# A two-layer graph and expert kernel: x also loaded transposed, the tables of the slots made during the first row block, and a scalar chain with independent operations side by side

## Chip, cores and metric

The kernel runs on one core of one Trainium2 chip. The metric is device microseconds of one launch. Before the change the median of 3 runs is 378.17 us (376.89 to 378.90).

## What is computed

The reference has two parts over 4096 rows of 128 features. The graph part normalises x, multiplies by a 128x128 weight in hyperbolic space, adds a bias there, and multiplies by a 4096x4096 adjacency matrix; the expert part is a two-layer network in which each group of 64 rows uses one of 16 experts. Cut to what matters here:

```python
h = proj(mobius_matvec(weight, layernorm(x)))      # per row: norms, artanh, tanh of the row
h = proj(mobius_add(h, proj(expmap0(bias))))
x_tangent = logmap0(h)                             # a row factor times (x @ weight.T) + a row factor times bias
support = adj @ x_tangent                          # 4096x4096 by 4096x128
x = x + proj(expmap0(relu(logmap0(proj(expmap0(support))))))
out = x + ffn(layernorm(x), route_id)              # 64 groups of 64 rows, 16 experts, two layers
```

`logmap0` and its relatives reduce to numbers per row: x_tangent[t] = gain[t] * (x @ w.T)[t] + bias_gain[t] * bias. In the kernel these are row[20] and row[21], 128x32 tiles with one number for each of the 4096 rows.

## The kernel before, in words

The program is written per engine by hand, with semaphores; the order on each engine is the order of the code, there is no scheduler.

**Head.** SP (the DMA queue, L330) loads the route ids, the weight and bias, then x in four pieces of 512 KB (L337), small parameters, the first 7 units of adjacency of 512 KB (`unit`, a ring of 7) and one of 1 MB (`last`), and the experts' weights (`weff`, four times 2056 KB). TensorE turns each quad of x tiles (`transpose_quad`, L1004), ScalarE copies the turned quad out of PSUM (`copy_x`, L473), TensorE multiplies it by the weight (L1021), ScalarE copies the product to `xm` (L485), its mean column (L487), and its squares (L498 with a sum per tile for quads 0 to 3; L493 without a sum for quads 4 to 7, which VectorE sums at L762). VectorE meanwhile takes the 32 tile statistics (`stats_tile`, L643), most of them placed by `link` (L648) in the gaps of another chain: the tables of the slots (L661 to L717), which say which groups share an expert. Two small TensorE steps belong to them (L1027, L1032). After that VectorE aggregates the statistics (L734) and works through a long chain of 128x32 operations (L771 to L830) to row[20] and row[21]: a root by three Newton steps (`inverse_root`, L719), an artanh (`artanh`, L741, whose logarithms ScalarE makes), a second root, a tanh on ScalarE, the Moebius addition, a third root and a second artanh. `link` gives an operation a semaphore increment and makes the next one wait for it. The last operation, L830, signals `gains_ready`.

**Row blocks.** On `gains_ready` TensorE first runs 9 matmuls to warm up (`keep_warm`, L992), then the 8 row blocks of 512 rows. In block 0, ScalarE scales the tiles (L519), VectorE adds the bias term (`sum_quad`, L839) and signals `xt_sum` tile by tile, and TensorE multiplies each tile in full fp32 (L1079, L1070). Each ring unit used by TensorE (`first_used`) lets SP load the next (L361). ScalarE and VectorE also split x_tangent into a high and a low part (L529, L850). From block 1 on, ScalarE makes the high part of each adjacency unit (L525), VectorE the low part (L836), TensorE three matmuls per tile (L1091 to L1093).

**Experts.** A software pipeline over 40 slots at the end, which reads the tables of the slots.

Of the kernel before, what the change touches and what calls it, by code (L numbers as in the profile page):

```python
# [87 lines left out]
def build(nc, x, adj_t, w, bias, route, wi_t, bi, wr_t, ws_t, wo_t, bo, x2t_dram, out_t):  # L88
    with ExitStack() as ctx:
# [59 lines left out]
        with ExitStack() as early:  # L149
# [5 lines left out]
            sc = sb_early("sc", [P, 22, KT])  # L155
# [6 lines left out]
        row = [sc[:, n, :] for n in range(22)]  # L162
# [25 lines left out]
        mx_pair = [pairs[1 + n][:, :, 0:2 * (D + 1)].rearrange("p a (t d) -> p a t d", t=2) for n in range(2)]  # L188


        x_loaded = [sem(f"x_loaded{n}") for n in range(4)]
        w_loaded = sem("w_loaded")
# [15 lines left out]
        x_in_psum = sem("x_in_psum")  # L208
        x_turned = sem("x_turned")
# [3 lines left out]
        squares_summed = sem("squares_summed")  # L213
# [110 lines left out]
        SQUARES_ON_ACT = 4  # L324
# [6 lines left out]
        def _(sp):  # L331
            sp.dma_start(r_int[:, 0:GROUPS], route.rearrange("(a n) -> a n", a=1).to_broadcast([GROUPS, GROUPS])).then_inc(route_loaded, 16)
            sp.dma_start(r_int[:, GROUPS:GROUPS + 1], route.rearrange("(n a) -> n a", a=1)).then_inc(route_loaded, 16)
            sp.dma_start(w_sb, w).then_inc(w_loaded, 16)
            sp.dma_start(b_col[:, :], bias.rearrange("(p a) -> p a", a=1)).then_inc(w_loaded, 16)
            for n in range(4):
                sp.dma_start(xm[:, n * 8:(n + 1) * 8, :],  # L337
                             x.rearrange("(p t) d -> p t d", p=P)[:, n * 8:(n + 1) * 8, :]).then_inc(x_loaded[n], 16)
            sp.dma_start(b_bc[:, :], bias.rearrange("(a n) -> a n", a=1).to_broadcast([P, D])).then_inc(wload, 16)
# [128 lines left out]
        def _(act):  # L468
# [3 lines left out]
            def copy_x(g):  # L472
                act.wait_ge(x_in_psum, g + 1)  # L473
                if g >= 2:
                    act.wait_ge(mx_in_psum, g - 1)
                nc.scalar.activation(work[:, g % 2, :], bank[g % 2], ACT.Copy).then_inc(x_turned, 1)

            copy_x(0)
            for g in range(QUADS):
                if g + 1 < QUADS:  # L480
                    copy_x(g + 1)
                act.wait_ge(mx_in_psum, g + 1)
                mx = mx_pair[g % 2]
# [5 lines left out]
                if g >= SQUARES_ON_ACT:  # L489

                    if g >= SQUARES_ON_ACT + 2:
                        act.wait_ge(squares_summed, g - SQUARES_ON_ACT - 1)
# [139 lines left out]
        def _(dve):  # L632
            V = nc.vector
            chain, tile = [0], [0]

            def stats_tile():

                t = tile[0]
                if t == KT:
                    return  # L640
# [3 lines left out]
                tile[0] += 1  # L644

            def link(ins):

                chain[0] += 1  # L648
                ins.then_inc(dve_step, 1)
                stats_tile()  # L650
                dve.wait_ge(dve_step, chain[0])


            dve.wait_ge(w_loaded, 32)
            link(V.tensor_reduce(w_mean[:, :], w_sb, AX_X, ALU.add))
            link(V.tensor_scalar(w_mean[:, :], w_mean[:, :], 1.0 / D, None, ALU.mult))
            V.tensor_tensor(bsc[:, 0:1], b_col[:, :], b_col[:, :], ALU.mult)
            V.tensor_scalar(w_sb, w_sb, w_mean[:, :], None, ALU.subtract).then_inc(w_centred, 1)


            dve.wait_ge(route_loaded, 32)  # L661
            link(V.tensor_copy(r_f[:, :], r_int[:, :]))

            link(V.tensor_scalar(valid[:, :], r_f[:, :], 0.0, None, ALU.is_ge))
            link(V.scalar_tensor_tensor(out=valid[:, :], in0=r_f[:, :], scalar=float(EXPERTS - 1), in1=valid[:, :],
                                        op0=ALU.is_le, op1=ALU.mult))
            link(V.scalar_tensor_tensor(out=r_f[:, :], in0=r_f[:, :], scalar=-float(EXPERTS), in1=valid[:, :],
                                        op0=ALU.add, op1=ALU.mult))
            link(V.tensor_scalar(r_f[:, :], r_f[:, :], float(EXPERTS), None, ALU.add))
            own = r_f[:, GROUPS:GROUPS + 1]  # L670
            dve.wait_ge(consts_made, 3)
            V.tensor_scalar(rt[1], r_f[:, 0:GROUPS], own, None, ALU.is_gt)
            link(V.tensor_scalar(rt[0], r_f[:, 0:GROUPS], own, None, ALU.is_equal))
            V.tensor_tensor(rt[2], rt[0], later, ALU.mult)
            link(V.tensor_tensor(rt[3], rt[0], earlier, ALU.mult))

            link(V.tensor_reduce(rc[:, 0:1], rt[3], AX_X, ALU.add))
            link(V.tensor_copy(rci[:, 0:1], rc[:, 0:1]))
            link(V.tensor_scalar(rci[:, 1:2], rci[:, 0:1], 1, None, ALU.bitwise_and))
            link(V.tensor_copy(rc[:, 1:2], rci[:, 1:2]))  # L680
            link(V.tensor_scalar(rc[:, 2:3], rc[:, 1:2], -1.0, 1.0, ALU.mult, ALU.add))

# [521 lines left out]
```

## Time and profile before

| | us |
|---|---|
| median of 3 runs | 378.17 |
| the profiled execution's own time | 376.28 |
| its span in the trace | 374.8 |
| TensorE busy | 332.5 (89%) |
| VectorE busy | 272.2 (73%) |
| ScalarE busy | 236.5 (63%) |
| mean GB/s of DMA | 231 |

All times below are microseconds from the span's start. Busy shares are means over stages of different limits: what a change is worth is read from the stage that it lies in. PE is TensorE, DVE VectorE, ACT ScalarE, POOL GpSimd, SP the engine that issues most DMAs. A fp32 matmul stands as two instructions in the trace.

### The profile page before, as it was taken

The page shows a single profiled execution, that of the slowest core. Times are in us where ns is not written, and L with a number is a line of the kernel's source. Part 1 is how long each engine was busy: PE and PEld are TensorE (multiplying, and loading weights), DVE is VectorE, ACT ScalarE, POOL GpSimd, SP SyncE. Part 2 cuts the span into 40 slices and gives each one's busy share as a digit, 9 for nine tenths or more (in the row PEclk, how much of TensorE's full clock was granted, in tenths as well). Part 3 has the DMA queues.
Part 4 walks back from the last instruction along what each step waited for, and adds up shares of the span by engine and source line. Part 5 has one row for each costly group of instructions (what it writes and reads, how often), then busy time and mean ns, then how long its engine had stood idle before and what let it go on. Part 6 is the DMA issues. An engine that isn't in the chain of part 4 may idle for free.

```text
span 374.8 us, 6901 instructions
## 1 busy us (share of the span) xinstructions
PE 332.5 (89%) x1767; PEld 260.6 (70%) x1767; DVE 272.2 (73%) x683; ACT 236.5 (63%) x547; POOL 80.5 (21%) x130
## 2 busy tenths in 40 slices
PE   0970089999999999999999999998599999999996
PEld 0860054468688687786877868843499999999995
DVE  0898877247998889988889898946646666666671
ACT  1585185259787795886968959446355565556553
POOL 3000000001343212032120320221522433433310
PEclk9996579999999999999999999999989999999999
DMA  5999919899999999999999999440001111111111
GB/s 159 368 414 424 413 21 289 308 314 333 403 327 337 414 361 369 402 334 411 371 383 366 369 403 342 161 169 0 0 21 25 30 28 25 25 28 28 24 25 30
DMA packets 32549, 86.69 MB, mean 231 GB/s; under 512 B 14480, under 2 KB 14992, under 8 KB 30864
## 3 DMA queue, kind: packets, MB, share of 16 engines
q1 hardware_dynamic: 31408, 82.77, 60.5%
q0 software_dynamic: 1120, 3.67, 2.8%
q8 instruction: 9, 0.15, 0.2%
q14 instruction: 12, 0.10, 0.1%
HBM read 82.24 MB, written 4.19 MB: 231 GB/s over the span
## 4 chain that ended last, share of the span: by engine, by line
PE 80%; DVE 9%; issue 3%; ACT 3%; POOL 2%; DMA 1%; SPq 1%; POOLq 0%; DVEq 0%; ACTq 0%
PE banks L1127 22%; PE banks L1091 11%; PE banks L1093 11%; PE banks L1092 11%; PE banks L1070 7%; PE banks L1079 6%; PE banks L1138 5%; DMA xm<-x 1%; POOL ga L429 1%; DVE sc L739 1%; PE banks L996 1%; PE banks L1048 1%; PE banks L1114 1%; ACT adj_hi L525 1%; DVE adj_lo L836 1%
## 5 line engine op out<-in xcount | busy, mean ns | idle before, releaser
L836 DVE TENSOR_TENSOR adj_lo<-raw,adj_hi 128x1024 fp32r<-128x1024 f32 x98 | 116.6, 1228 | 30.2 <-ACT adj_hi L525 28.3
L525 ACT ACTIVATE adj_hi<-raw 128x1024 fp32r<-128x1024 f32 x98 | 102.5, 1065 | 40.9 <-DMA raw<-adj_t 28.3
L617 ACT ACTIVATE work<-banks,f_w 128x128 f32<-128x128 f32 x160 | 58.8, 368 | 45.5 <-PE banks L1127 36.3
L1091 PE MATMUL banks<-adj_hi,xt_hi 128*128 128x512 f32 x196 | 80.5, 411 | 0.4 <-DVE adj_lo L836 0.4
L1093 PE MATMUL banks<-adj_hi,xt_lo 128*128 128x512 f32 x196 | 76.5, 390 | 0.0
L1092 PE MATMUL banks<-adj_lo,xt_hi 128*128 128x512 f32 x196 | 76.3, 389 | 0.0
L940 DVE TENSOR_TENSOR f_w<-weff,ws 128x1028 f32<-128x1028 f32 x40 | 49.2, 1235 | 28.4 <-ACT work L617 27.9
L461 POOL COPY f_h<-raw 128x128 f32 x80 | 37.0, 492 | 62.1 <-PE banks L1127 56.4
L1127 PE MATMUL banks<-work,f_w 128*128 128x128 f32 x320 | 46.7, 290 | 0.9 <-ACT work L617 0.5
L1127 PE MATMUL banks<-f_h,f_w 128*128 128x128 f32 x320 | 43.2, 279 | 3.1 <-POOL f_h L461 3.1
L1127 PEld LDWEIGHTS banks<-work,f_w 128*128 128x128 f32 x320 | 39.1, 192 | 8.3 <-ACT work L617 8.3
L1091 PEld LDWEIGHTS banks<-adj_hi,xt_hi 128*128 128x128 f32 x196 | 36.8, 188 | 9.4 <-issue 2.0
L1092 PEld LDWEIGHTS banks<-adj_lo,xt_hi 128*128 128x128 f32 x196 | 36.9, 188 | 8.8 <-issue 1.7
L1127 PEld LDWEIGHTS banks<-f_h,f_w 128*128 128x128 f32 x320 | 39.8, 195 | 3.9 <-issue 3.9
L1093 PEld LDWEIGHTS banks<-adj_hi,xt_lo 128*128 128x128 f32 x196 | 36.8, 188 | 7.9
L429 POOL TENSOR_TENSOR ga<-ga,f_expo 128x8 f32<-128x8 f32 x8 | 14.2, 1775 | 88.0 <-DVE ga L870 88.0
L1070 PE MATMUL banks<-raw,xm 128*128 128x512 f32 x64 | 28.8, 592 | 0.0
L975 DVE SCALAR_TENSOR_TENSOR rl<-banks,bo_col,x2t 128x64 f32<-128x64 f32 x80 | 19.0, 278 | 12.0 <-PE banks L1138 11.0
L1138 PE MATMUL banks<-work,wo_sb 128*128 128x128 f32 x160 | 24.8, 279 | 0.5 <-ACT work L617 0.5
L1079 PE MATMUL banks<-raw,xm 128*128 128x512 f32 x56 | 24.2, 592 | 0.0
L435 POOL TENSOR_TENSOR rstd_b<-var_b,f_expo 128x4 f32<-128x4 f32 x8 | 12.1, 1511 | 54.0 <-DVE var_b L900 54.0
L996 PE MATMUL banks<-ones,ident 128*128 128x128 f32 x18 | 4.0, 418 | 21.0 <-DVE sc L830 21.0
(186 smaller groups left out, 351.0 us busy)
## 6 DMA issues: line engine op xcount, KB each, us to landing
raw<-adj_t SPq DMA_DIRECT2D x112, 512.0 KB, 6.4
weff<-wr_t SPq DMA_DIRECT2D x4, 2056.0 KB, 27.2
raw<-adj_t SPq DMA_DIRECT2D x8, 1024.0 KB, 8.2
out_t<-rl SPq DMA_DIRECT2D x80, 32.0 KB, 1.4
xr<-x POOLq DMA_DIRECT2D x8, 256.0 KB, 7.4
xm<-x SPq DMA_DIRECT2D x4, 512.0 KB, 6.8
x2t_dram<-x2t_out POOLq DMA_DIRECT2D x6, 256.0 KB, 6.8
x2t<-x2t_dram SPq DMA_DIRECT2D x1, 1536.0 KB, 6.8
```

Of the source, the lines that this page charges most:

```text
L461: nc.gpsimd.tensor_copy(f_h0[q][:, :].rearrange("p (k g n) -> p k g n", k=KH, g=2)[:, :, g, :], h0[:, :, bass.ds(src[g], GR)]).then_inc(ga ...
L525: nc.scalar.activation(adj_hi[:, part_of(par, h), :], unit[h % RING], ACT.Copy).then_inc(hi_made, 1)
L617: nc.scalar.activation(dst[:, k * P:(k + 1) * P], bank[first + k][:, 0:P], ACT.Relu, bias=weights[:, at:at + 1]).then_inc(made, 1)
L836: V.tensor_tensor(adj_lo[:, at, :], unit[h % RING], adj_hi[:, at, :].bitcast(F32), ALU.subtract).then_inc(lo_made, 1)
L940: V.tensor_tensor(f_w[q][:, :].rearrange("p (k n) -> p k n", n=HB), weff[:, :, bass.ds(e, 1), :].rearrange("p k a n -> p k (a n)"), ws[:, ...
L1070: mm = T.matmul(bank[par][:, :], xm[:, t, :], last[:, k * ROWS:(k + 1) * ROWS], start=False, stop=(t == KT - 1))
L1079: mm = T.matmul(bank[par][:, :], xm[:, t, :], unit[half % RING][:, k_in * ROWS:(k_in + 1) * ROWS], start=(t == 0), stop=False)
L1091: T.matmul(bank[par][:, :], xt_hi[:, t, :], hi, start=(t == 0), stop=False)
L1092: T.matmul(bank[par][:, :], xt_hi[:, t, :], lo, start=False, stop=False)
L1093: mm = T.matmul(bank[par][:, :], xt_lo[:, t, :], hi, start=False, stop=False)
L1127: mm = T.matmul(bank[first + m][:, 0:P], w[:, at:at + P], h[:, k * P:(k + 1) * P], start=(k == 0), stop=(k == KH - 1))
L1138: mm = T.matmul(bank[WO_BANK + q % 2][:, 0:P], wo_sb[:, k, :], f_h2[q % 2][:, k * P:(k + 1) * P], start=(k == 0), stop=(k == KH - 1))
```

## The change

x comes a second time, transposed on the host (`x_t`), in four pieces of 512 KB between those of x, into a new tile `xt_in`; TensorE's transposes of x and ScalarE's copies of them go. The route ids are loaded after x. All squares are summed by ScalarE tile by tile. The products use three PSUM pairs instead of two. VectorE takes the statistics at once, and the tables of the slots move, as a Python generator that is advanced once per tile, between the bias sums of row block 0, with their two small TensorE steps after the third and fourth chunk of block 0. In the scalar chain independent operations are put beside linked ones, the logarithms are asked for before the comparison, and the division by the denominator moves off the way to the third root.

```diff
-            sp.dma_start(r_int[:, 0:GROUPS], route.rearrange("(a n) -> a n", a=1).to_broadcast([GROUPS, GROUPS])).then_inc(route_loaded, 16)
-            sp.dma_start(r_int[:, GROUPS:GROUPS + 1], route.rearrange("(n a) -> n a", a=1)).then_inc(route_loaded, 16)
...
             for n in range(4):
...
+                sp.dma_start(xt_in[:, n * 8:(n + 1) * 8, :], x_t[:, n * 8:(n + 1) * 8, :]).then_inc(xt_loaded[n], 16)
+            sp.dma_start(r_int[:, 0:GROUPS], route.rearrange("(a n) -> a n", a=1).to_broadcast([GROUPS, GROUPS])).then_inc(route_loaded, 16)
...
-            def copy_x(g):
...
-                if g >= SQUARES_ON_ACT:
...
-                    nc.scalar.activation(sq[:, g % 2, :].rearrange("p (a t d) -> p a t d", a=2, t=2), mx[:, :, :, 0:D],
-                                         ACT.Square).then_inc(mx_squared, 1)
-                    continue
...
+            def link(ins):
+
+                chain[0] += 1
+                ins.then_inc(dve_step, 1)
+                next(beside[0], None)
+                dve.wait_ge(dve_step, chain[0])
...
+            for t in range(KT):
+                stats(t)
...
+            def first_artanh():
+                for _ in range(6):
+                    yield
+                yield from logarithms(2)
+                V.tensor_tensor(row[19], row[5], row[12], ALU.add)
...
+            beside[0] = first_artanh()
+            inverse_root(row[6], row[2], KT)
...
+            V.tensor_tensor(row[16], row[15], row[15], ALU.mult)
             link(V.tensor_tensor(row[9], row[15], row[6], ALU.mult))
...
+            V.tensor_scalar(row[23], row[16], -1.0, 1.0, ALU.mult, ALU.add)
             link(V.tensor_tensor(row[14], row[18], row[9], ALU.mult))
+            stt(row[11], row[23], 2.0, row[18], ALU.mult, ALU.mult)
             link(V.tensor_scalar(row[14], row[14], 2.0, 1.0, ALU.mult, ALU.add))
...
+            def denominators():
+                yield
+                V.reciprocal(row[17], row[16])
...
+            beside[0] = denominators()
+            inverse_root(row[8], row[4], KT)
...
+            def tables():
+
+                dve.wait_ge(route_loaded, 32)
+                known(V.tensor_copy(r_f[:, :], r_int[:, :]))
+                yield
...
+                dve.wait_ge(slot_mm, 1)
+                dve.wait_ge(meta_step, met[0])
+                known(V.tensor_tensor(rc[:, 3:4], bank[6][0:GROUPS, 511:512], rc[:, 1:2], ALU.subtract))
+                yield
...
                     stt(xm[:, t, :], b_bc[:, :], row[21][:, t:t + 1], xm[:, t, :], ALU.mult, ALU.add).then_inc(xt_sum, 1)
+                    next(beside[0], None)
...
+                if g >= 3:
+                    pe.wait_ge(mx_squared, g - 2)
                 for q in range(4):
...
+                    mm = T.matmul(mx_pair[g % 3][:, q // 2, q % 2, :], xt_in[:, 4 * g + q, :], wt_sb, start=True, stop=True)
...
+                    if first and c == 2:
+                        slots_of_groups()
+                    if first and c == 3:
+                        tables()
```

How the order moves, at three places.

VectorE, the Moebius addition between the tanh and the third root. `sc` holds the row numbers, `bsc` numbers of the bias; a wait on `dve_step` is the link to the operation before. Before:

```order
L802 TENSOR_SCALAR sc<-sc 128x32 [waits fn_done,dve_step]
L803 TENSOR_TENSOR sc<-sc 128x32 [waits dve_step]
L804 TENSOR_TENSOR sc<-sc 128x32 [waits dve_step]
L806 TENSOR_TENSOR sc<-sc 128x32 [waits dve_step]
L807 TENSOR_SCALAR sc<-sc 128x32 [waits dve_step]
L739 SCALAR_TENSOR_TENSOR sc<-sc,bsc 128x32 [waits dve_step]
L809 TENSOR_SCALAR sc<-sc 128x32 [waits dve_step]
L810 RECIPROCAL sc<-sc 128x32 [waits dve_step]
```

Now:

```order
L727 TENSOR_SCALAR sc<-sc 128x32 [waits fn_done]
L729 TENSOR_TENSOR sc<-sc 128x32 [waits dve_step]
L730 TENSOR_TENSOR sc<-sc 128x32
L731 TENSOR_SCALAR sc<-sc 128x32 [waits dve_step]
L732 TENSOR_TENSOR sc<-sc 128x32
L630 SCALAR_TENSOR_TENSOR sc<-sc 128x32 [waits dve_step]
L734 TENSOR_SCALAR sc<-sc 128x32
```

Every second operation has lost its wait; the reciprocal has left this place. From L802 to the root there were 19 operations with 19 waits; from L727 there are 16 with 10.

VectorE in row block 0, around the fifth quad of tiles (`xm` the tiles, `rc`, `x2t_out` and `trash` belong to the tables). Before:

```order
L739 SCALAR_TENSOR_TENSOR xm<-b_bc,sc,xm 128x128 [waits mx_scaled] x4
L850 TENSOR_TENSOR xt_lo<-xm,xt_hi 128x512 [waits xt_hi_made]
```

Now:

```order
L630 SCALAR_TENSOR_TENSOR xm<-b_bc,sc,xm 128x128 [waits mx_scaled]
L828 TENSOR_TENSOR rc<-banks,rc 64x1 [waits meta_step,slot_mm]
L630 SCALAR_TENSOR_TENSOR xm<-b_bc,sc,xm 128x128 [waits mx_scaled]
L831 TENSOR_SCALAR x2t_out<-x2t_out,rc 64x40 [waits meta_step]
L832 TENSOR_SCALAR x2t_out<-x2t_out,rc 64x40
L834 MEMSET trash 1x10 x4
```

The operations of the tables now stand between the tiles' sums, and one of them waits for a TensorE step of the same row block.

TensorE, the two steps of the tables. Before, among the products of the head:

```order
L1027 MATMUL banks<-rc,rl 64x1 [waits even_ready]
L1009 MATMUL banks<-ident,xm 128x128 [waits x_turned,x_loaded1]
L1009 MATMUL banks<-ident,xm 128x128 x3
L1021 MATMUL banks<-x2t_out,work 128x129 [waits mx_squared,x_turned]
L1021 MATMUL banks<-x2t_out,work 128x129 x3
L1032 MATMUL banks<-x2t_out,rc 1x40 [waits lead_ready]
```

Now, within the matmuls of row block 0:

```order
L1059 MATMUL banks<-rc,rl 64x1 [waits even_ready]
L1112 MATMUL banks<-raw,xm 128x512 [waits xt_sum,unit_loaded6]
L1112 MATMUL banks<-raw,xm 128x512 [waits xt_sum]
L1112 MATMUL banks<-raw,xm 128x512 [waits xt_sum,unit_loaded0]
L1112 MATMUL banks<-raw,xm 128x512 [waits xt_sum]
L1065 MATMUL banks<-x2t_out,rc 1x40 [waits lead_ready]
```

The first stands after tile 11 of the block, the second after tile 15; the third `unit_loaded` row is the first unit that is loaded only after the ring has turned.

## Rows read from the trace of the kernel before

**Rows 1.** Chain that ended last (start, length, what), head, block 0, last chunk of block 2

```profile
12.93 1.93 PE banks L1021 x8
...
48.53 4.04 PE banks L996 x18
52.56 24.04 PE banks L1079 x56
...
124.12 3.43 PE banks L1070 x8
```

**Rows 2.** Busy time by stretch: PE, PEld, DVE, ACT, POOL, then clock, DMA share, GB/s

```profile
30.00:40.00 10.00, 0.00 (x0) 0.00 (x0) 8.73 (x43) 5.01 (x8) 0.00 (x0) 0.59 1.01 428
150.00:200.00 50.00, 50.00 (x217) 38.35 (x216) 44.49 (x83) 38.97 (x73) 9.05 (x8) 1.00 1.00 381
```

**Rows 3.** Timeline of SP, the head's DMA issues, and landing times of x's four

```profile
1.08 0.58 SPq L332 DMA_DIRECT2D r_int<-route  x1
2.34 0.58 SPq L334 DMA_DIRECT2D x2t_out<-w  x1
3.44 2.08 SPq L337 DMA_DIRECT2D xm<-x  x4
...
DMA to landing us min/median/max: 5.6/6.8/8.0
```

**Rows 4.** Timeline of DVE (start, length, instruction, idle before), the statistics

```profile
9.08 0.29 DVE L643 BATCH_NORM_STATS2 st<-xm 128x6 f32<-128x128 f32 x1 [3.28 <-DMA xm<-x]
...
13.79 2.01 DVE L643 BATCH_NORM_STATS2 st<-xm 128x6 f32<-128x128 f32 x10
...
22.02 2.20 DVE L734 BATCH_NORM_AGGREGATE mv<-st 128x2 f32<-128x6 f32 x32
```

**Rows 5.** Timeline of DVE, the scalar chain

```profile
24.25 0.18 DVE L771 TENSOR_SCALAR sc<-mv 128x32 f32<-128x32 f32 x1
...
28.02 1.28 DVE L762 TENSOR_REDUCE sc<-sq 128x4 f32<-128x512 f32 x2
...
33.40 0.18 DVE L786 TENSOR_SCALAR sc<-sc 128x32 f32<-128x32 f32 x1
...
36.10 0.19 DVE L788 TENSOR_TENSOR sc<-sc 128x32 f32<-128x32 f32 x1
36.21 0.18 DVE L789 TENSOR_TENSOR sc<-sc 128x32 f32<-128x32 f32 x1
36.43 0.19 DVE L790 TENSOR_TENSOR sc<-sc 128x32 f32<-128x32 f32 x1
...
41.84 0.18 DVE L722 TENSOR_SCALAR tmp_i<-sc 128x32 int32<-128x32 int32 x1
...
48.28 0.19 DVE L830 TENSOR_TENSOR sc<-sc 128x32 f32<-128x32 f32 x1
```

**Rows 6.** Timeline of ACT, one quad of products in the head

```profile
16.91 0.65 ACT L485 ACTIVATE xm<-banks 128x512 f32<-128x512 f32 x1
...
17.44 0.35 ACT L498 ACTIVATE sq<-banks 128x128 f32<-128x128 f32 x1
...
18.44 0.70 ACT L476 ACTIVATE work<-banks 128x512 f32<-128x512 f32 x1
```

**Rows 7.** Timeline of PE and the chain, the two steps of the tables

```profile
16.11 0.27 PE L1027 MATMUL banks<-rc,rl 64*64 64x1 f32 x2
...
18.28 0.46 PE banks L1032 x10
```

**Rows 8.** Page, GB/s moved in 40 slices of 9.37 us

```profile
GB/s 159 368 414 424 413 21 289 308 314 333 403 327 337 414 361 369 402 334 411 371 383 366 369 403 342 161 169 0 0 21 25 30 28 25 25 28 28 24 25 30
```

**Rows 9.** First ring reload, first high part of block 1, a wait in 173:197

```profile
54.31 0.33 SPq L361 DMA_DIRECT2D raw<-adj_t  x1
...
70.12 1.06 ACT L525 ACTIVATE adj_hi<-raw 128x1024 fp32r<-128x1024 f32 x1 [8.29 <-DMA raw<-adj_t]
...
ACT adj_hi L525 <- PE banks L1093: 1.4, 4, 0.5
```

More of the change, by code:

```diff
@@ L161, in build @@
             trash = sb_early("trash", [1, SLOTS // 4, 4])
-        row = [sc[:, n, :] for n in range(22)]
+            xt_in = sb_early("xt_in", [P, KT, P])
+        row = [sc[:, n, :] for n in range(25)]
         with ExitStack() as split:
@@ L633, in _, with stt, stats @@
             V = nc.vector
[L634 to L640, printed above, removed]
+            chain, beside, met = [0], [iter(())], [0]
+            def link(ins):
[3 more added lines that the diff above has]
+                dve.wait_ge(dve_step, chain[0])
+            def stt(o, a, s, b, op0, op1):
+                return V.scalar_tensor_tensor(out=o, in0=a, scalar=s, in1=b, op0=op0, op1=op1)
+            def stats(t):
                 if t % 8 == 0:
@@ L698, in _ @@
-            link(V.tensor_tensor(m[5], m[4], m[0], ALU.mult))
-            link(V.tensor_tensor(m[5], m[5], m[3], ALU.add))
-            link(V.tensor_scalar(m[1], m[1], -1.0, 1.0, ALU.mult, ALU.add))
-            for n in range(4):
-                ins = V.memset(trash[:, :, n], float(TRASH + 2 * n))
-            link(ins)
-            flat_trash = trash[:, :, :].rearrange("a s four -> a (s four)")
-            V.tensor_tensor(m[6], m[1], flat_trash, ALU.mult)
-            link(V.scalar_tensor_tensor(out=m[7], in0=flat_trash, scalar=1.0, in1=m[4], op0=ALU.add, op1=ALU.mult))
@@ L730, in _ @@
-            while tile[0] < KT:
-                stats_tile()
+            for t in range(KT):
+                stats(t)
             dve.wait_ge(stats_made, KT)
@@ L789, in _ @@
+            beside[0] = first_artanh()
+            inverse_root(row[6], row[2], KT)
             link(V.tensor_tensor(row[14], row[2], row[6], ALU.mult))
+            for _ in beside[0]:
+                pass
+            link(V.memset(bsc[:, 7:8], 0.0))
             V.tensor_tensor(row[14], row[14], row[19], ALU.mult).then_inc(fn_asked, 1)
             dve.wait_ge(bias_tanh, 1)
-            link(V.scalar_tensor_tensor(out=bsc[:, 4:5], in0=bsc[:, 3:4], scalar=MAX_NORM, in1=bsc[:, 2:3],
-                                        op0=ALU.min, op1=ALU.mult))
@@ new lines, in _, with second_artanh @@
+            link(V.tensor_tensor(row[6], row[6], row[17], ALU.mult))
+            V.tensor_scalar(row[10], row[6], MAX_NORM, None, ALU.min).then_inc(fn_asked, 1)
+            dve.wait_ge(fn_asked, 3)
+            def second_artanh():
+                V.tensor_tensor(row[20], row[20], row[24], ALU.mult)
+                yield
+                V.tensor_tensor(row[21], row[21], row[24], ALU.mult)
+                for _ in range(4):
+                    yield
+                yield from logarithms(5)
@@ L911, in block_step @@
                 if isinstance(b, int) and b == 0:
+                    beside[0] = tables()
                     sum_quad(0)
@@ L915, in block_step @@
                         lo_quad(g)
+                        next(beside[0], None)
+                    for _ in beside[0]:
+                        pass
+                    dve.wait_ge(meta_ready, 1)
                     dve.wait_ge(xt_sum, KT)
@@ L1035, in rows_of_block, with tables @@
+            def tables():
+                pe.wait_ge(lead_ready, 1)
+                for k, (col, h) in enumerate(((rc[:, 7:8], 0), (ones[0:GROUPS, 0:1], 0), (r_f[:, GROUPS:GROUPS + 1], 0),
+                                              (rc[:, 7:8], 1), (ones[0:GROUPS, 0:1], 1))):
+                    mm = T.matmul(bank[6][0:1, k * SLOTS:(k + 1) * SLOTS], col, lead[:, h, :], start=True, stop=True)
+                mm.then_inc(tables_mm, 1)
             def rows_of_block(b, par):
```

302 lines of the change are left out of this document (153 added, 149 removed).

## The prediction

> **What bounds the kernel now.** I read the chain of waits first. From 52.56 on it is TensorE nearly alone: the first 28 tiles of row block 0 take 24.04 us, the last four of a block 3.43 [rows 1], and in the later blocks TensorE is busy 50.00 of 50 us with a granted clock of 1.00, its upper level of 2.4 GHz [rows 2]. Block 2 ends at 127.55 and block 0 at 80.03, so a later block takes 23.8 us. Ahead of that it does nothing for more than 20 us: in 30 to 40 us no matmul runs, while VectorE is busy 8.73 of 10 [rows 2]. What TensorE waits for is the end of VectorE's scalar chain: L830 starts at 48.28 and lasts 0.19 [rows 5], the warm-up follows at 48.53 for 4.04 us, then block 0 [rows 1]. So every microsecond by which L830 ends earlier moves block 0 forward, and, as TensorE has no pause behind it, the end too, unless the adjacency doesn't come as fast.
>
> The chain falls in two: statistics and tables until 24.25 [rows 4], the scalar chain until 48.47 [rows 5]. Inside it, a linked operation follows the one before after 0.22 us, one without a wait after 0.11: L788, L789, L790 start at 36.10, 36.21, 36.43 [rows 5]. From L786 at 33.40 to L788 at 36.10 there are 12 linked operations: 0.225 each.
>
> The sum is made against the profiled execution: 376.28 us, of which the span is 374.8. The median of the runs shown lies 1.9 us above it.
>
> **Part 1, the statistics.** The first piece of x lands for the first statistic at 9.08 [rows 4]. The four pieces take 5.6 to 8.0 us to land, and the last is issued at about 5.0 (four issues in 2.08 us from 3.44) [rows 3], so it lands at about 13.0: 1.31 us per 512 KB. Now the route DMAs stand behind x: w goes out at 1.08 instead of 2.34 [rows 3], and the first piece lands at 7.8. The last piece of x is seventh in the row instead of fourth: 7.8 + 6 x 1.31 = 15.7. Its eight statistics at 0.20 (ten in 2.01) and 32 aggregates (2.20) [rows 4] end at 19.55, where it was 24.25: **4.7 us gained**. Bounds for the spacing: 1.23 us, were all at the 428 GB/s of [rows 2], and 1.6, were the eight pieces as slow as the first slices; that is 19.0 to 21.3.
>
> **Part 2, the scalar chain**, from row to row [rows 5], linked at 0.225, unlinked at 0.11:
> - 24.25 to 28.02 (3.77): one more copy, 3.88.
> - 28.02 to 33.40 (5.38): the sums of squares (a pair takes 1.28, there are two pairs) go, and the end of the artanh goes beside the next root: 10 linked, 2 unlinked, 2.47.
> - 33.40 to 36.43 (3.03): the artanh's end and a linked memset come in; most stand in gaps, 3.35.
> - 36.43 to 41.84 (5.41): the wait for the tanh with one link less, 0.75; then 10 linked and 6 unlinked operations in place of 19 linked, some reading a number per partition, 3.05; together 3.80.
> - 41.84 to 48.47 (6.63): the third root with the reciprocal beside it (11 linked and 0.25 for what doesn't fit into the gaps, 2.73), 1 unlinked and 3 linked to the second artanh (0.79), there 10 linked and 5 unlinked (2.85): together 6.37.
>
> Together 19.87 instead of 24.22: **4.35 gained**, and the chain ends at 39.4. If the operations beside fit wholly into the gaps it is 0.8 less; if each costs a whole link, see the third rival.
>
> **What has to be ready for that.** ScalarE: a quad takes 0.53 for the copies and 1.00 for four squares [rows 6], without the turned copy. The first turned piece lands at 9.1, a quad of products takes 1.93 us at its first [rows 1]; eight quads at 1.53 from 11.0 end at 23.3, and if TensorE stayed slow throughout, at 9.1 + 8 x 1.93 + 1.53 = 26.1. VectorE asks for them at 19.55 + 3.88 + 2.47 = 25.9. So ScalarE's extra squares cost nothing, or 0.2. If that cover went, each late microsecond would be one of the end.
>
> The Trainium skill speaks against this part: "VectorE: DVE Perf Modes", sections "The DRAIN you can't avoid" and "Rules for kernel authors", says that in a chain of Vector operations the semaphores cost nothing extra, that only the number of operations counts. Here the rows differ, 0.11 against 0.22 [rows 5]. By the rule the new chain of some 106 operations would take 106 x 0.22 = 23.3 us and part 2 would gain 0.9 instead of 4.35.
>
> **Part 3, the tables in block 0.** TensorE, idle when it did them, now does them on the path: 0.27 and 0.46 us [rows 7], about **0.75 lost** with the change of operands (bounds 0.5 and 1.2). VectorE had slack there: a quad of tiles takes TensorE 4 x 0.858 (24.04 / 28) = 3.43, VectorE about 1.7, with the tables 2.3. It waits for the first step until TensorE has done tile 11 (54.0), having summed 17 tiles; `lead_ready` follows near 55 and TensorE asks after tile 15, at 57.4. VectorE is through at about 63, when the first high part of block 1 is made: that was 17.6 after block 0's start (70.12 against 52.56) [rows 9], now about 62; TensorE needs it at 71.6. No stall in either direction.
>
> **Part 4, the DMAs.** The turned copy of x is 2.1 MB more; at the 414 to 424 GB/s of slices 3 and 4 of 9.37 us each [rows 8] it is 5.0 us. Before, the head's loads ended within slice 5, near 46.9 (slice 6 moves 21 GB/s), and SP reloaded the ring at 54.31 [rows 8, 9]: 7.4 us without work. Now they end at 46.9 - 1.26 + 5.0 = 50.6, while block 0 starts at 39.4 + 4.1 = 43.5 and first asks for a reload at 45.2. That unit queues behind the experts' weights, lands at 52 to 54, and TensorE wants it at tile 14, at 43.5 + 14 x 0.858 + 0.3 = 55.8. From there a unit serves 1.72 us and takes 1.27 to load, so the queue empties. Cost: none, with 2 to 4 us to spare. That is the thinnest cover.
>
> **Sum:** 4.7 + 4.35 - 0.75 = 8.3 us. The execution of 376.28 becomes 368.0; on the median of the runs **369.9 us**.
>
> **Rivals.**
> 1. *The reload comes late.* If the head's DMAs run at the loop's 381 GB/s [rows 2] instead of 415, the 17.8 MB until the first reloaded unit (slices 2 to 5, 2.1 MB and one unit) take 46.7 us from 8.1: 54.8, and 2 us of landing make it too late for 55.8. Each microsecond more is paid; 4 us late gives 373.9. For: the experts' weights have never before met the reloads. Against: 413 to 424 GB/s in three slices [rows 8].
> 2. *Slower: the row blocks are bound by DMA, not by TensorE.* DMA engines show a share of 1.00 at 381 GB/s [rows 2]. If that is all they can give, an earlier start gives nothing, and the 2.1 MB come on top: 2.1 / 0.381 = 5.5, less 1.26 for the earlier start: 4.2 slower, 382.4. A block wants 8.9 MB (512 x 4096 numbers of adjacency are 8.4, and 256 KB each of x and x2) in the 23.8 us of [rows 1], 374 GB/s; below that as the highest rate it decides. Against: 428 GB/s in the head [rows 2], and ScalarE waits for TensorE to free its buffers, 4 times in 24 us [rows 9], which a late DMA would not allow.
> 3. *The operations beside cost a whole link each.* Some 20 of them at up to 0.13 more: 2.6 us, giving 372.5. Against: [rows 5], though those gaps were filled by only one operation.
>
> To the second: the Trainium skill's "DMA: Bandwidth & Descriptors", section "Bandwidth", puts the HBM's share of one core at about 358 GB/s. By it a block of 8.9 MB takes 24.9 us, longer than TensorE's 23.8, and the change would lose. The trace disagrees: 428 GB/s over 10 us, 413 and more over 28 [rows 2, 8].
>
> **How the numbers follow.** My case, a gain of 6.5 to 10 us: 0.70. Rival 1, 3 to 6.5: 0.12. Rival 3 beyond what the forecast's range takes in: 0.09. Rival 2: 0.05. Two effects that cancel, or the tables holding TensorE for several us: 0.04, no change. A measurement can tell about 0.5%, 1.9 us, from no change. Faster 0.91, same 0.04, slower 0.05. The range: at its low end the widest gain, 10.2, and a us of spread between runs, 367.0; at its high end rival 1 with 4 us late, 374.0. Outside lie rival 2, the no-change case and the tails.
>
> **What would show it.** Right: L830's successor ends near 39.4, and the aggregates end near 19.6; ScalarE's last square before 25.9; block 0 lasts 28.2 us from its first matmul, 0.75 more than before; the warm-up is again 4.0 us; no matmul of block 0 waits for the eighth unit; the block ends lie 23.8 us apart as before. Wrong: a TensorE pause near tile 14, ring reloads that land later than they are used, block distances over 23.9 (rival 2), or a chain after the aggregates of over 22 us (rival 3).

## The result, and the profile after

The changed kernel takes 368.81 us (median of 4 runs, 368.24 to 369.31) against 377.93 of the kernel before in the same set (376.89 to 378.90): a ratio of 0.9759, 95% interval 0.9729 to 0.9789, 9.1 us less. The profiled execution took 368.88 us with a span of 367.4; the one before, 376.28 with 374.8. So the profiles account for 7.4 us of the 9.1: the profiled execution of before lay under its median.

The chain of waits of the changed kernel, from the end of the scalar chain to the end of row block 0 (start, length, what; answers to [rows 1]):

```profile
39.68 0.11 DVE sc L775
39.80 0.04 issue
39.84 3.77 PE banks L1039 x18
43.62 1.73 PE banks L1112 x4
45.37 10.83 DMA raw<-adj_t
56.20 0.04 issue
56.24 1.98 PE banks L1112 x4
58.23 0.45 PE banks L1065 x10
58.67 10.50 PE banks L1112 x24
69.17 3.43 PE banks L1103 x8
72.61 0.23 PE banks L1124
```

Three numbers stand here. The chain ends at 39.79 instead of 48.47: 8.68 us gained. The warm-up takes 3.77 instead of 4.04: 0.27 gained. Block 0 lasts from 43.62 to 72.61, 28.99 us, where it was 52.56 to 80.03, 27.47: 1.52 lost. Together 7.43, which is the difference of the spans. The line "DMA raw<-adj_t" is new: a unit that SP asked for at 45.37, when TensorE had freed the first ring place, came at 56.20, and TensorE stood waiting for it: 0.21 us idle, and 0.26 more because the two tiles that follow take 1.98 where two tiles in one piece take 1.72.

VectorE until then (start, length, instruction, idle before; answers to [rows 4, 5]):

```profile
6.31 1.65 DVE L635 BATCH_NORM_STATS2 st<-xm 128x6 f32<-128x128 f32 x8 [1.62 <-DMA xm<-x]
11.50 1.65 DVE L635 BATCH_NORM_STATS2 st<-xm 128x6 f32<-128x128 f32 x8 [3.54 <-DMA xm<-x]
13.86 1.65 DVE L635 BATCH_NORM_STATS2 st<-xm 128x6 f32<-128x128 f32 x8 [0.71 <-DMA xm<-x]
16.66 1.65 DVE L635 BATCH_NORM_STATS2 st<-xm 128x6 f32<-128x128 f32 x8 [1.16 <-DMA xm<-x]
18.34 2.22 DVE L646 BATCH_NORM_AGGREGATE mv<-st 128x2 f32<-128x6 f32 x32
20.59 0.18 DVE L684 TENSOR_SCALAR sc<-mv 128x32 f32<-128x32 f32 x1
...
30.93 0.19 DVE L729 TENSOR_TENSOR sc<-sc 128x32 f32<-128x32 f32 x1
31.05 0.18 DVE L730 TENSOR_TENSOR sc<-sc 128x32 f32<-128x32 f32 x1
31.26 0.18 DVE L731 TENSOR_SCALAR sc<-sc 128x32 f32<-128x32 f32 x1
...
39.60 0.18 DVE L775 TENSOR_TENSOR sc<-sc 128x32 f32<-128x32 f32 x1
```

Each group of eight statistics waits for its piece of x; nothing else ends these waits. The scalar chain runs from 20.59 to 39.78, 19.2 us. L730, without a wait, starts 0.12 after L729; L731, which waits, 0.21 after L730.

The chain is 5.0 us shorter than before (24.22), and not by the waits alone. Before, VectorE summed the squares of quads 4 to 7 inside it, in two pairs. The first pair starts at 28.02 ([rows 5]) and the operation behind it at 29.22; the second pair and the operation behind it stand at

```profile
31.31 1.28 DVE L762 TENSOR_REDUCE sc<-sq 128x4 f32<-128x512 f32 x2
32.51 0.18 DVE L752 TENSOR_TENSOR sc<-sc 128x32 f32<-128x32 f32 x1
```

Each pair held the chain for 1.20 us. So 2.4 of the 5.0 come from ScalarE making these sums, and the other 2.6 are what the waits saved, less the operations that came in (106 in place of 104, though the four sums went). This split is read from the rows; no run puts the sums back.

By stretch (TensorE, weight loads, VectorE, ScalarE, GpSimd, clock, DMA share, GB/s; answers to [rows 2]):

```profile
30.00:40.00 10.00, 0.16 (x1) 0.16 (x1) 8.77 (x57) 2.04 (x5) 0.00 (x0) 0.50 1.03 434
40.00:50.00 10.00, 10.00 (x34) 6.42 (x35) 8.11 (x35) 10.00 (x32) 0.00 (x0) 0.85 1.00 424
...
150.00:200.00 50.00, 50.00 (x219) 38.89 (x219) 44.18 (x83) 39.35 (x79) 9.06 (x8) 1.00 0.99 375
```

The DMAs move 434 GB/s just ahead of block 0 and 424 over its start, and the later blocks are as before: TensorE busy throughout, blocks 23.6 to 23.9 us apart.

### The profile page after: what moved, and what is told of

It is laid out like the page before. It is cut to its first block, busy times and chain, and to the rows that moved or that the text cites. A ratio compares the mean times of both kernels' runs of the same rounds, so it can differ in the third digit from the quotient of the medians.

```text
span 367.4 us, 6845 instructions
## 1 busy us (share of the span) xinstructions
PE 330.0 (90%) x1735; PEld 257.9 (70%) x1735; DVE 268.3 (73%) x685; ACT 234.3 (64%) x567; POOL 79.1 (22%) x130
## 4 chain that ended last, share of the span: by engine, by line
PE 77%; DVE 8%; DMA 6%; issue 3%; ACT 2%; POOL 2%; SPq 1%; POOLq 0%; DVEq 0%; ACTq 0%
PE banks L1164 23%; PE banks L1124 11%; PE banks L1126 11%; PE banks L1125 11%; PE banks L1103 7%; PE banks L1175 5%; PE banks L1112 4%; DMA xm<-x 3%; DMA raw<-adj_t 3%; DVE sc L630 1%; POOL ga L429 1%; PE banks L1039 1%; PE banks L1151 1%; PE banks L1081 1%; ACT adj_hi L511 1%
## 5 line engine op out<-in xcount | busy, mean ns | idle before, releaser
L1164 PEld LDWEIGHTS banks<-f_h,f_w 128*128 128x128 f32 x320 | 39.5, 195 | 3.9 <-issue 3.9
L1103 PE MATMUL banks<-raw,xm 128*128 128x512 f32 x64 | 28.8, 592 | 0.0
L1112 PE MATMUL banks<-raw,xm 128*128 128x512 f32 x56 | 25.0, 598 | 0.2 <-DMA raw<-adj_t 0.2
L426 POOL DMA_DIRECT2D xr<-x x7 | 5.5, 791 | 81.5 <-PE banks L1088 63.2
L435 POOL TENSOR_TENSOR rstd_b<-var_b,f_expo 128x4 f32<-128x4 f32 x8 | 11.1, 1394 | 54.0 <-DVE var_b L938 54.0
```

The source lines that it names most:

```text
L1103: mm = T.matmul(bank[par][:, :], xm[:, t, :], last[:, k * ROWS:(k + 1) * ROWS], start=False, stop=(t == KT - 1))
L1112: mm = T.matmul(bank[par][:, :], xm[:, t, :], unit[half % RING][:, k_in * ROWS:(k_in + 1) * ROWS], start=(t == 0), stop=False)
L1164: mm = T.matmul(bank[first + m][:, 0:P], w[:, at:at + P], h[:, k * P:(k + 1) * P], start=(k == 0), stop=(k == KH - 1))
```

## The experiments

Three sets of four kernels (1 to 4, 5 to 8, 9 to 12), each on one chip with its own runs of the kernel before (medians 378.45, 377.76 and 378.37). Between sets, differences of a microsecond in the medians are no evidence; there the profiles decide. The theory: the gain is the earlier end of the scalar chain, made by fewer waits, by the sums of squares gone to ScalarE and by the tables out of the way; part of it is lost in block 0 to the tables' steps on TensorE and to a reload that queues behind the experts' weights. The rivals: waits cost nothing, so the gain has another source; the turned copy of x is what gains; the row blocks are bound by DMA.

**1. The base.** The changed kernel unaltered.

> The changed kernel unaltered, as the base of this set on the same chip. Every theory: 368.8 us, the scalar chain 19.2 us from the first operation on the aggregates to the last, the first reloaded unit in use at 56.2, block 0 29.0 us.

Measured: 369.74 us (369.48 to 371.24). The chain takes 19.2 us (19.93 to 39.14), the reload is in use at 56.81. Block 0 takes 29.78 instead of 29.0, and the clock says why: in the run above the granted clock had risen from its lower level (0.50, 1.2 GHz) by 43.0, 3.2 us after the warm-up's first matmul; here not before 45. The window rows of this run:

```profile
43.00:44.00 1.00, 1.00 (x3) 0.53 (x3) 0.83 (x4) 1.00 (x4) 0.00 (x0) 0.50 1.11 452
44.00:45.00 1.00, 1.00 (x3) 0.44 (x2) 1.00 (x9) 1.00 (x4) 0.00 (x0) 0.50 0.77 329
```

and the same microsecond of the run above:

```profile
43.00:44.00 1.00, 1.00 (x7) 0.76 (x7) 0.83 (x6) 1.00 (x4) 0.00 (x0) 0.99 0.93 395
```

The first four matmuls of block 0 took 2.64 us here, 1.73 there. So single profiles differ by some 0.9 us for this alone, and block 0 is compared with an eye on it.

**2. Every operation linked.**

```diff
+            def alone(ins):
+                chain[0] += 1
+                ins.then_inc(dve_step, 1)
+                dve.wait_ge(dve_step, chain[0])
...
-            V.tensor_tensor(row[16], row[15], row[15], ALU.mult)
+            alone(V.tensor_tensor(row[16], row[15], row[15], ALU.mult))
```

and so for 19 more places, four of which run in both artanhs: 24 operations.

> 20 of the operations that stand beside linked ones in the scalar chain get a wait of their own; the number of operations and what they compute stay. Theory that the wait is what costs (0.11 us without it, 0.22 with it, about 0.18 where the operation fills a gap): the chain takes 2.5 to 3.5 us longer, 21.7 to 22.7 instead of 19.2, and the total rises by 2.5 to 3.5, a little less where the reload of the ring then comes in time. Rival, the Trainium skill's rule that semaphores in a chain of Vector operations cost nothing extra (VectorE: DVE Perf Modes): no change in the chain, total the same within 0.3.

Measured: 372.34 us (371.97 to 372.65), 2.6 more. The chain takes 22.8 us (19.94 to 42.72), 3.6 more; the same operations as above stand at

```profile
31.30 0.20 DVE sc L735
31.53 0.20 DVE sc L736
```

0.23 apart instead of 0.12 (the chain of waits of this run). That is 3.6 / 24 = 0.15 us for each wait. The number of operations is the same, so the link is what costs; it is an increment and a wait, and this run does not part the two. The Trainium skill's "VectorE: DVE Perf Modes", section "Rules for kernel authors", advises to reduce the count of operations and not the semaphores; this run disagrees by 3.6 us in the chain. The total rose by 1 us less, because block 0 took 28.78 us (47.00 to 75.78) where the base took 29.78. Two things make that 1.0: a little later, it found its reload in time (in the base the pause cost 29.78 - 0.91 - 28.51 = 0.36, with the block of experiment 4, which has neither pause nor a late clock), and the other 0.6 is the clock, which cost 0.9 in the base and 0.3 here (the first twelve tiles take 10.56, 10.30 at the upper level).

**3. x turned on the chip.** The second load goes; TensorE's transposes and ScalarE's copies of them come back; all else as changed.

```diff
-                sp.dma_start(xt_in[:, n * 8:(n + 1) * 8, :], x_t[:, n * 8:(n + 1) * 8, :]).then_inc(xt_loaded[n], 16)
...
+            def copy_x(g):
+                act.wait_ge(x_in_psum, g + 1)
+                nc.scalar.activation(work[:, g % 2, :], bank[g % 2], ACT.Copy).then_inc(x_turned, 1)
...
+            def transpose_quad(g):
+                pe.wait_ge(x_loaded[g // 2], 16)
+                for q in range(4):
+                    mm = T.transpose(bank[g % 2][:, q * P:(q + 1) * P], xm[:, 4 * g + q, :], ident[:, :])
+                mm.then_inc(x_in_psum, 1)
```

> The transposed x is not loaded; TensorE turns x and ScalarE copies it out of PSUM as in the kernel before; all else as changed. Theory that the turned copy gives little: x lands 2 to 4 us earlier, the statistics end near 17, the reload of the ring is in time, and ScalarE at about 2.0 us a quad ends its squares at 26 to 27 and sets when the chain goes on; total 0.4 to 1.3 us less than the changed kernel. Rival, that the turned copy is a main part of the gain: ScalarE falls so far behind that the total rises by 3 us or more.

Measured: 368.85 us (367.94 to 369.80), 0.9 under the base, as the theory had it; the rival's 3 us more are out. VectorE's timeline shows both sides of it:

```profile
14.40 2.22 DVE L657 BATCH_NORM_AGGREGATE mv<-st 128x2 f32<-128x6 f32 x32
...
26.56 0.18 DVE L710 TENSOR_SCALAR sc<-sc 128x32 f32<-128x32 f32 x1 [3.68 <-ACT sq L495]
...
39.31 0.18 DVE L786 TENSOR_TENSOR sc<-sc 128x32 f32<-128x32 f32 x1
```

The aggregates end 3.3 us earlier than in the base (16.62 against 19.90), then VectorE waits 3.68 for ScalarE's squares, and the chain ends at 39.49 against 39.14. The turned copy takes 0.5 us a quad off ScalarE and puts four pieces of 512 KB among those of x; in this kernel the two cancel. Without the copy the first reload also lands in time, at 50.45. The gain does not come from the copy.

This run tells something of the tables too. Its x comes without the copy, as in the kernel before, and its aggregates end 7.6 us earlier than there (16.62 against 24.22). The first statistic is 2.25 earlier (6.83 against 9.08); most of the rest is the tables, whose operations and TensorE step kept VectorE until 22.02 before. No run moves the tables alone.

**4. The weights after the reloads.**

```diff
-            for lk in range(LAYERS * KH):
+            for lk in range(LAYERS * KH - 1):
                 sp.dma_start(weff[:, lk, 0:EXPERTS, :], wr_t[:, lk, :, :]).then_inc(wr_loaded[lk], 16)
...
+                if isinstance(b, int) and b == 0:
+                    lk = LAYERS * KH - 1
+                    sp.dma_start(weff[:, lk, 0:EXPERTS, :], wr_t[:, lk, :, :]).then_inc(wr_loaded[lk], 16)
```

> The fourth piece of the experts' weights (2056 KB) is issued after block 0's reloads instead of ahead of them. Theory that the reload queues behind the weights: the first reloaded unit lands about 5 us earlier, near 51, no matmul waits for it, block 0 lasts 28.5 to 28.6 instead of 29.0, total 0.35 to 0.45 less. Rival, that the pause near tile 14 has another cause or that the time is lost again when the later reloads queue: no change within 0.15.

Measured: 368.30 us (367.93 to 369.72), 1.4 under the base, as between the profiled executions (368.25 against 369.63); in these 0.9 of it is the clock at block 0's first matmuls, and the edit can claim the pause alone, 0.36 in the base. The chain of waits of this run:

```profile
43.45 10.30 PE banks L1115 x24
53.75 0.20 PE banks L1062 x2
53.95 3.63 PE banks L1115 x8
57.59 0.45 PE banks L1068 x10
58.03 10.50 PE banks L1115 x24
68.53 3.43 PE banks L1106 x8
```

The DMA has gone from it: the first reload, issued at 45.20, lands at 52.4, not as early as the 51 that was expected but in time. Block 0 takes 28.51 us: 0.48 less than in the changed kernel, the whole pause. What is left over block 0 before (27.47) is the tables' two steps: 0.20 and 0.45, and 0.20 more on the tiles behind each (four tiles 3.63, twelve 10.50, where without a step ahead they take 3.43 and 10.30). That is 1.05.

**5. x ahead.** SP loads the last two pieces of x ahead of the last two of the turned x.

```diff
-            for n in range(4):
+            for turned, n in ((0, 0), (1, 0), (0, 1), (1, 1), (0, 2), (0, 3), (1, 2), (1, 3)):
```

> The last two pieces of x are loaded ahead of the last two pieces of the turned x. Both theories: the statistics and with them the scalar chain end 1.2 to 1.4 us earlier. Theory that the reload of the ring, which queues behind all that the head loads, then sets the pace of block 0: the first reloaded unit is in use at the same moment as in the changed kernel (56.2 to 56.8), so the pause before tile 14 grows by what the chain gains, and the total stays within 0.2 us. Rival, the reload is no limit or moves with its issue: total 1.2 to 1.4 less.

Measured: 370.04 us (369.33 to 370.95), no gain. The chain of waits:

```profile
38.31 4.21 PE banks L1041 x18
42.52 1.95 PE banks L1114 x4
44.48 12.57 DMA raw<-adj_t
57.10 1.98 PE banks L1114 x4
```

The warm-up starts 0.9 earlier than in the base (38.31 against 39.19), SP asks for the reload 1.6 earlier (44.48 against 46.06), and the unit comes 0.3 later (57.10 against 56.81). It waits for the load ahead of it, not for its issue: the reload sets the pace here, and what the chain gains is lost to it: block 0 ends at 73.46, in the base at 73.17.

**6. The tables' steps in the head.** The route ids come by GpSimd's queue; VectorE makes the first parts of the tables after the statistics of 8 and of 16 tiles, and TensorE's two steps follow the products of quads 2 and 5.

```diff
+            made = tables()
             for t in range(KT):
                 stats(t)
+                if t == 7:
+                    while next(made) != "even":
+                        pass
+                if t == 15:
+                    while next(made) != "lead":
+                        pass
...
+                if g == 2:
+                    slots_of_groups()
+                if g == 5:
+                    tables()
```

> The route ids come by GpSimd's queue, the first parts of the tables are made by VectorE between the statistics of the pieces of x, and TensorE's two steps of the tables stand among the products of the head again; the rest of the tables stays in block 0. Theory that TensorE's two steps cost about 0.75 us on the path of block 0, with VectorE idle enough ahead of the aggregates: block 0 lasts 0.45 to 0.75 less and the total falls by as much (the first step, 0.27, lies ahead of the pause for the reload and is swallowed by it where there is one). Rival, that VectorE's work then delays the statistics or the products: the chain ends later and the total does not fall.

Measured: 367.94 us (366.04 to 369.17), a spread too wide to tell so small a step by. The warm-up and block 0 in the chain of waits:

```profile
39.58 4.15 PE banks L1044 x18
43.72 24.03 PE banks L1121 x56
67.75 3.43 PE banks L1112 x8
```

28 tiles in one piece again, 24.03 as in [rows 1], and 27.47 for the block. The scalar chain starts at 20.4 and ends at 39.5 (20.6 and 39.8 in the changed kernel), so the tables cost VectorE nothing here. Block 0 is 1.5 shorter: 1.05 for the steps, and the pause of 0.48, which is gone too: the last of the experts' weights lands at 52.9 here instead of 54.9, and the first reload at 54.15. So this run changes the DMAs as well as TensorE's steps. The expectation had missed the 0.20 behind each step and kept the pause.

**7. The warm-up early.** The weights as in 4, and

```diff
+            pe.wait_ge(fn_done, 3)
+            keep_warm(27)
             pe.wait_ge(gains_ready, 1)
-            keep_warm(9)
```

> The fourth piece of the experts' weights goes behind block 0's reloads, as in the run before with that edit, and TensorE's warm-up starts when the tanh is done, with 27 instead of 9 matmuls, so that it runs beside the scalar chain instead of behind it. Theory that the start of block 0 alone sets the end while the adjacency comes in time: block 0 starts 3 us or more earlier than with the weights alone moved, near 40, and the total is 3 to 4 us under that kernel's 368.3. Rival, that the row blocks are then bound by the DMAs: block 0 starts early, but the pauses for the ring grow by the same amount and the total stays within 1 us of 368.3.

Measured: 367.72 us (365.75 to 368.39). Block 0 starts at 40.41, 3.04 earlier than with the weights alone, and ends 2.8 earlier. Block 1 then takes 24.15 instead of 23.6, with ScalarE waiting for the ring, so that block 7 ends 2.3 us earlier (236.59 against 238.91). The profiled execution is only 1.0 shorter (367.21 against 368.25), the median 0.6: after block 7 this execution took 1.3 us more, which is the tenth experiment's subject. So the total came out where the rival had it, within 1 us of 368.3, but not for its reason: of the 3.04 that block 0 started earlier, block 1 lost 0.5 to the ring and block 0 another 0.2.

**8. 2 MB more in the loop.**

```diff
+                if isinstance(b, int) and b == 1:
+                    sp.wait_ge(wr_loaded[0], 16)
+                    sp.dma_start(weff[:, 0, 0:EXPERTS, :], wr_t[:, 0, :, :]).then_inc(again, 16)
```

> After the units of row block 1, 2056 KB of the experts' weights are loaded a second time, to the same place. Theory that TensorE bounds the row blocks and the DMAs have room: total up by 0.5 us at most. Rival 2 of the prediction, the row blocks bound by DMA: up by 5 to 5.6 us (2.1 MB at 375 to 420 GB/s).

Measured: 371.97 us (369.82 to 372.56), 2.2 over the base, and block 7 ends 1.8 later (241.92 against 240.08). Neither theory held: of a transfer that takes 5.0 us or more, some 2 are paid and 3 are absorbed. The blocks are bound by TensorE, with about 3 us in hand at that point; rival 2 would have paid all of it.

**9. x ahead and the weights after the reloads,** the edits of 4 and 5.

> Both edits at once: the last pieces of x ahead of the turned ones, and the fourth piece of the experts' weights behind block 0's reloads. Theory that the late reload swallowed what the earlier chain gained: with the reload out of the way block 0 starts near 42 and ends near 70.7 (73.2 with neither edit, 72.0 with the weights alone, 73.5 with x alone), a further 1.3 us under the kernel with the weights alone. Rival, that the pieces of x bring nothing whatever the reload does: block 0 ends near 72.0.

Measured: 368.09 us (367.05 to 368.34), 0.2 under experiment 4, in another set, where 1.3 was expected. The theory's 70.7 for the end of block 0 misses; it is 71.82, near the rival's 72.0, but not for the rival's reason. Block 0 starts 0.6 earlier than in experiment 4, at 42.87, and ends 0.14 earlier. The aggregates end 1.0 earlier (19.13 against 20.12) and the warm-up starts 0.76 earlier, but takes 4.21 instead of 4.03, and the first twelve tiles take 10.74 instead of 10.30. The clock of this run, and of experiment 4, in the same stretch:

```profile
43.00:44.00 1.00, 1.00 (x2) 0.25 (x2) 1.00 (x5) 1.00 (x5) 0.00 (x0) 0.69 1.07 436
```

```profile
43.00:44.00 1.00, 1.00 (x5) 0.67 (x5) 0.83 (x4) 1.00 (x4) 0.00 (x0) 0.94 1.04 444
```

The clock rose later although the warm-up began earlier. With the reload out of the way it is the clock that swallows the earlier start, in this execution; the times of the others, which have no profile, can't tell how often.

**10. Idle matmuls ahead of the experts.**

```diff
             h0_sums(BLOCKS - 1)
+            for _ in range(12):
+                T.matmul(bank[1][:, 0:P], ident[:, :], ones[:, :], start=True, stop=True)
```

> The changed kernel with 12 idle matmuls on TensorE where it waits 3.1 us for the first group of the experts; nothing else. Theory that the time from the end of row block 7 to the end of the run, which took 128.0, 129.3 or 130.6 us in the profiled runs so far, depends on whether the granted clock falls to its lower level in that pause: always near 128.0, total 1 to 1.5 us less, and less spread between executions. Rival, the steps have another cause (DMAs, GpSimd): no change, 129.3 on the whole.

Measured: 367.86 us (367.09 to 369.08), 1.9 under the base, in another set. From the end of block 7 (236.19 and 3.59) to the end of the profiled execution (367.85) it took 128.07 us. TensorE's window row of this run, then of experiment 5, where the same stretch took 130.6, then of the changed kernel, 129.3:

```profile
260.00:270.00 10.00, 9.07 (x75) 8.34 (x74) 6.61 (x9) 4.69 (x13) 6.40 (x14) 1.00 0.05 11
```

```profile
260.00:270.00 10.00, 7.49 (x39) 7.04 (x40) 4.81 (x7) 2.77 (x9) 6.36 (x12) 0.66 0.00 0
```

```profile
260.00:270.00 10.00, 8.27 (x55) 7.63 (x56) 5.64 (x8) 3.73 (x11) 6.14 (x13) 0.83 0.04 8
```

Clock and time go together in these three and in all fourteen profiled executions: in the ten us from 20 after the end of block 7 the granted clock is 1.00 where the rest took 128.0 or 128.1, 0.83 where it took 129.3 to 129.6, 0.66 where it took 130.6. Of the eleven executions without these matmuls one took 128.0 (experiment 6, whose clock stayed up without them), seven 129.3 to 129.6, three 130.6; the three with them 128.0 to 128.1. The spread between executions did not shrink as expected (2.0 us); that the clock at block 0's start, which is left, makes it is not shown.

**11. All five edits,** those of 4, 5, 6, 7 and 10.

> x ahead, the weights' fourth piece after the reloads, the tables' first parts and TensorE's two steps in the head, the warm-up beside the scalar chain, idle matmuls before the experts. Theory that TensorE's start sets the end as long as the ring is filled in time: row block 7 ends near 234.6 (236.6 with the early warm-up and the late weights alone), total 362.5 to 364. Rival, that the ring's DMAs now set the pace of block 1, as the 24.15 us of that block with the early warm-up hint: block 7 ends at 236 or later, total 364.5 or more.

**12. x turned on the chip, with the early warm-up and the idle matmuls,** the edits of 3, 10 and the second part of 7; the weights stay where they were.

> x turned by TensorE again, no turned copy loaded, the rest as changed, with the early warm-up and the idle matmuls before the experts. Theory that the turned copy brings nothing to the total and costs 2.1 MB of a ring that has little to spare: row block 7 ends near 237, total 365 to 366, as good as the changed kernel with the same two edits and the weights moved (367.7 less 1.3 for the clock). Rival, that the turned copy is worth its load: 367 or more.

Measured: 364.91 us (363.38 to 365.68; ratio to before 0.9650, interval 0.9613 to 0.9687) and 364.09 (363.95 to 365.60; 0.9646, 0.9612 to 0.9680). Both beat both kernels. The second has no turned copy at all, and is as fast as the first. But block 7 ends at 237.2 in experiment 11, where 234.6 was expected, and at 237.6 in experiment 12, both later than in experiment 7 (236.59). In experiment 11 the tables' first parts, which wait 1.6 us for the route ids, put the aggregates at 18.05 where experiment 9 had 16.91. The larger part is the clock, in both: in experiment 12 the first twelve tiles take 12.23 where experiment 7 needed 10.54, and in experiment 11 block 0 takes 29.4 where experiment 6, which also has the tables' steps in the head, needed 27.47. The rival of experiment 11, that the ring sets the pace of block 1, had block 7's end right and the reason not: block 1 takes 23.6. Window rows of experiment 12, then of experiment 7:

```profile
39.00:40.00 1.00, 0.00 (x0) 0.00 (x0) 0.45 (x3) 0.76 (x3) 0.00 (x0) 1.00 0.96 411
41.00:44.00 3.00, 3.00 (x5) 1.08 (x4) 2.82 (x13) 3.00 (x11) 0.00 (x0) 0.50 1.01 430
```

```profile
39.00:40.00 1.00, 0.33 (x3) 0.14 (x2) 0.42 (x4) 0.60 (x3) 0.00 (x0) 1.00 0.90 378
41.00:44.00 3.00, 3.00 (x9) 1.33 (x8) 2.83 (x14) 3.00 (x10) 0.00 (x0) 1.00 1.00 425
```

The clock rose about 4 us after the warm-up's start there, in experiment 7 about 6, so the 27 matmuls were done sooner, TensorE then stood for 2.0 us (2.3 in experiment 11) until the first tile was ready, and the clock fell back to its lower level from 41 to 44 and more. In experiment 7 the pause was 1.1 and the clock did not fall. A warm-up that lasts until the tile is there would be the next step; it wasn't tried.

## Where the prediction was right, and where not

The total was forecast at 369.9 and came out at 368.81, in the range, and the way was the one forecast: an earlier end of the scalar chain, passed on to the end. The terms:

| | forecast | measured |
|---|---|---|
| first, last piece of x | 7.8, 15.7 | 6.31, 16.66 |
| aggregates end | 19.55 | 20.56 |
| scalar chain | 19.87 | 19.20 |
| chain ends | 39.4 | 39.79 |
| ScalarE's last square, asked for | 23.3, 25.9 | 24.3, 26.86 |
| warm-up | 4.0 | 3.77 |
| block 0 | 28.2 | 28.99 |
| sum on the profile | 368.0 | 368.88 |

- **Part 1** was mis-sized by 1.0. The spacing of the pieces, taken as 1.31 us from four pieces alone, is (16.66 - 6.31) / 6 = 1.73 on the mean, above the bound of 1.6 that was made of the slower slices. It is not even: from the second piece of x to the last it is (16.66 - 11.50) / 4 = 1.29, as taken; what was missed lies between the first and the second, 5.2 us for two pieces. What held them up there stays open. The gain is 3.7 and not 4.7. The bounds for the end, 19.0 to 21.3, held because the first piece came 1.5 earlier than forecast.
- **Part 2** was right in its mechanism, and 0.7 too dear: the operations beside fit almost wholly into the gaps, which was the lower bound given. Experiment 2 shows the part of the waits; that of the sums of squares, 2.4, is read from the rows. The rule weighed against it, by which 23.3 us were to be expected, does not hold here: at the same number of operations the chain takes 19.2 or 22.8, by the waits. Rival 3 is out.
- **ScalarE's cover** held by 2.5 us. Experiment 3 shows what it costs when gone: the chain waits 3.7.
- **Part 3**: 1.05 instead of 0.75, within its bounds. The step counted the two steps' own time and not the 0.20 more that the tiles behind each take.
- **Part 4** is the step that failed. The unit was forecast to land at 52 to 54, with 2 to 4 us to spare; it landed at 56.2, with nothing to spare and a pause that cost 0.48 us. It queued behind the weights as stated, but the end of the head's loads was mis-sized. The forecast took 46.9 for it in the kernel before, from slices of bytes moved, and added 3.7 to get 50.6. The weights' own rows, before and after, say when they landed:

```profile
L350 SPq DMA_DIRECT2D weff<-wr_t x4: 432/438/2523, 14.0 to 15.4; - x4
DMA to landing us min/median/max: 20.0/27.2/34.3
```

```profile
L350 SPq DMA_DIRECT2D weff<-wr_t x4: 432/490/1053, 20.7 to 22.3; - x4
DMA to landing us min/median/max: 18.8/25.8/32.7
```

The last landed at 15.4 + 34.3 = 49.7 before and at 22.3 + 32.7 = 55.0 after. So 2.8 us of the miss were in the reading of the kernel before, whose DMAs rested 4.6 us and not 7.4, and 1.6 in the shift, 5.3 instead of 3.7; what made the shift larger stays open. The unit landed 1.2 behind the weights. Experiments 4 and 5 show the queue from both sides.

- **Rival 1** had the time right, 54.8 and 2 us of landing, but not the reason: it wanted the head at 381 GB/s, and from 30 to 50 us the DMAs moved 434 and 424.
- **Rival 2**: the blocks stayed 23.6 to 23.9 us apart at 375 GB/s, and the head ran at up to 434. By the 358 GB/s that the Trainium skill's "DMA: Bandwidth & Descriptors", section "Bandwidth", gives each core when both cores of a pair stream, they would have needed 24.9; this kernel runs on one core, and its trace has more. But experiment 8 shows the reserve at only about 3 us.

On the profile the sum was 0.9 us too optimistic: 0.4 at the end of the chain and 0.8 in block 0, less 0.25 of the warm-up. On the median it was 1.1 too pessimistic: the forecast added 1.9, by which the profiled execution of before lay under its median then, while that of the changed kernel lay on its own (368.88 against 368.81). So it is in part luck that the total came so near: the 1.0 of part 1 and the 0.8 of block 0 stood against the 0.7 of part 2 and that 1.9.

## What to carry to other kernels

In a chain of small dependent VectorE operations look for those that can stand beside a linked one: each wait saved was worth 0.15 us here, as much as most of the operation. When a chain ahead of a DMA-fed loop gets shorter, check what the queue still holds at the new start, by the landing times of its loads and not by slices of bytes moved, and put loads that are needed last behind the first reloads. When a change takes work off one engine by loading more, undo that part alone: here it brought nothing.

## What was not expected of the hardware

TensorE's granted clock differs between executions where the program doesn't. After the start of the same warm-up of 9 matmuls it rose to its upper level after 3.2 us in one execution and 5.9 in another of the same kernel; after the pause before the experts, with the same 3.1 us wait, it stayed at 1.00 in one execution and showed 0.83 or 0.66 over 10 us in others, at 1.3 or 2.6 us of time. Part of the 0.7 to 3.4 us by which executions of one kernel differ here is this; how much of it in those without a profile stays open.
